# Second attention step by chunks of queries, the output projection inside it, and the next sequence's normalisation spread out

### What does this kernel compute?

```python
xn = layernorm(x)
# attention reads layernorm(xn) (weights ln_w, ln_b); 16 heads of 64
q, k, v = l2norm(xa @ Wq + bq), l2norm(xa @ Wk + bk), xa @ Wv + bv
state = q
for _ in range(2):
    att = softmax(state @ k.T)          # per head
    state = att @ v
s = xn + state @ Wo + bo
# feed-forward reads t = rmsnorm(xn) * norm_w
w = top2_softmax(t @ gate_w.T)          # 8 experts
h1[e] = t @ w1.T + 2 * (t @ a1[e].T) @ b1[e].T        # h3 alike
out = sum_e w[e] * ((silu(h1[e]) * h3[e]) @ w2.T + 2 * low_rank_e)
result = x + s * silu(out)
```

### What does the change do?

- Units of step 1 go by chunks of queries (all eight head pairs of one chunk, then the next). The half output projections of a chunk (128 tokens x 512 columns) run inside later units, one in each of 24 units; eight are left for the end of the step. The normalised input, the projection and the bias are added on VectorE, in the buffer that x was loaded to, and it is stored from there.
- The squared lengths of all 16 heads of a chunk are summed into one tile by eight matmuls with selecting weights; Ln and Exp run once for a chunk, 4 times for a sequence instead of 32. The shift is then a matmul over 32 rows, four of them (two tiles) issued in a row.
- The normalisation of the next sequence: the scales of all its tiles are taken at once; per tile, one pass on ScalarE and three on VectorE, at other places of the eight slices; the logits are copied at the start of a slice and not at its end.
- The first eight key and query projections are woven into the value stage. The value weights are kept in HBM as bf16 for the second sequence; x of the first sequence has 7 buffers, not 8; some feed-forward buffers change places, and inputs of the feed-forward stage are loaded during step 1.

```diff
+def unit_of(step, u):
+    return (u // NQ, u % NQ) if step == 0 else (u % NPAIR, u // NPAIR)
 def norm_at(t):
-    n = NU * step + u - NU + 1
-    return n if c == 8 and 0 <= n < NU else None
+    if c == 8 and step == 0 and u == NU - 2:
+        return 0
+    if c == 8 and step == 1 and u in (2, 4, 6):
+        return u // 2
+def proj_at(t):
+    return u - NPAIR if step == 1 and c == 12 and u >= NPAIR else None
+def early_jobs(b, i):
+    if b == 0:
+        if i == NT:
+            return [6, 7]
+        if i >= 4 and i % 4 < 2:
+            return [2 * (i // 4) - 2 + i % 4]
+        return []
+    if i == 0:
+        return [0, 1]
+    return [i // 2 + 1] if i % 2 == 0 and i <= 12 else []
...
# TensorE: the shift and the norm
-                        mm = e.matmul(pair(r)[:, 512 * h:512 * (h + 1)], negc[rows, :], nrm[u % 2][rows, :],
+            def shifts(t):
+                p, ch = unit_of(1, t // NT % NU)
+                for k in range(2):
+                    for h in range(2):
+                        rows = slice(64 * k + 32 * h, 64 * k + 32 * h + 32)
+                        col = 2 * p + h
+                        mm = e.matmul(pair(rot["S", b, t + k])[:, 512 * h:512 * (h + 1)],
+                                      negsel[rows, col:col + 1].to_broadcast([32, 128]), nrm[ch][rows, :],
+                                      start=False, stop=True)
+                    mm.then_inc(s_mm, 1)
...
-                e.matmul(pair(r)[:, 0:512], bd, sqb[n % 2], start=True, stop=True).then_inc(n_mm, 1)
+                for p in range(NPAIR):
+                    mm = e.matmul(pair(r)[:, 0:512], selsum[:, 128 * p:128 * (p + 1)], sq8[p],
+                                  start=(p == 0), stop=(p == NPAIR - 1))
...
# TensorE: the tile loop of the two steps
+                if d is not None:
+                    out_claim(d)
+                    out_project(d, 0)
                 if t + 2 < NX:
                     sims(t + 2)
                 if j is not None and j < NJ:
                     project(j, 1)
+                if d is not None:
+                    out_project(d, 1)
                 if t + 3 < NX:
                     sims(t + 3)
+                if NU * NT <= t + 2 < NX:
+                    shifts(t + 2)
                 values_sum(t)
                 values_sum(t + 1)
-            for i in range(NT):
-                r = rot["D", b, i]
...
+            for d in range(NU - NPAIR, NU):
+                out_claim(d)
+                out_project(d, 0)
+                out_project(d, 1)
...
# ScalarE
-            e.activation(nxb, xt[b][i % nx_of[b]], AF.Copy, scale=s3b[b][:, i:i + 1]).then_inc(l_nx, 1)
+            e.activation(x, x, AF.Identity, scale=s3b[b][:, i:i + 1], bias=nm3b[b][:, i:i + 1]).then_inc(l_np, 1)
...
-                e.activation(dx[i % 3], dx[i % 3], AF.Identity, scale=tvb[b][:, 3 * i:3 * i + 1],
-                             bias=nmrb[b][:, i:i + 1]).then_inc(d_xn, 1)
...
-                    if fl % 8 == 3:
+                    if fl % 8 == 1:
                         experts_in(b + 1, fl // 8)
...
# VectorE
+            for u in range(NU):
+                if u >= NPAIR:
+                    out_half(u - NPAIR)
                 unit_out(1, u)
...
+                if b + 1 < NB and fl % 8 == 7:
+                    logits_out(b + 1, fl // 8)
...
-                        if fl % 8 == 1:
-                            normalise_a(b + 1, i)
-                        if fl % 8 == 2:
-                            normalise_c(b + 1, i)
-                        if fl % 8 == 3:
-                            normalise_b(b + 1, i)
-                        if fl % 8 == 7:
-                            logits_out(b + 1, i)
+                    if b + 1 < NB and fl % 8 in (0, 2, 3):
+                        next_norm(b + 1, fl // 8, (0, None, 1, 2)[fl % 8])
```

More of the change, by code:

```diff
@@ L76, in rotation_order @@
                     use("S", b, t2)
-        for i in range(NT):
-            use("D", b, i)
+        for d in range(NU - NPAIR, NU):
+            use("D", b, d)
         for fl in range(NQ * NF + LAG):
@@ L146, in build_program @@
     nmrb = [sb(f"nmr{b}", [128, NT], F32) for b in range(NB)]
+    nm3b = [sb(f"nm3{b}", [128, NT], F32) for b in range(NB)]
     def region(name, nbytes):
@@ L196, in build_program @@
     rq = [r4(28672 + 2048 * n, 512, F32) for n in range(2)]
-    nrm = [r4(32768 + 1024 * n, 512, BF16) for n in range(2)]
-    lnt = r4(34816, 512, F32)
+    nrm = [r4(32768 + 1024 * n, 512, BF16) for n in range(NQ)]
+    lnt = r4(36864, 512, F32)
+    selsum = r4(38912, NPAIR * 128, BF16)
+    sq8 = [r5(20480 + 1024 * n, 512, BF16) for n in range(NPAIR)]
     wo = r0(0, ND * D, BF16)
@@ L254, in build_program @@
     w_cv = sem("w_cv")
-    x_ld = [sem(f"x_ld{n}") for n in range(8)]
+    x_ld = [sem(f"x_ld{n}") for n in range(7)]
     xs_ld = [sem("xs_ld0"), sem("xs_ld1")]
@@ L296, in build_program @@
     d_xn = sem("d_xn")
+    d_pre = sem("d_pre")
+    sel_ld = sem("sel_ld")
     d_mm = sem("d_mm")
     d_res = sem("d_res")
-    s_st = [sem("s_st0"), sem("s_st1")]
+    s_st = [sem(f"s_st{n}") for n in range(3)]
     nx_ld = [sem("nx_ld0"), sem("nx_ld1")]
@@ L457, in scaled @@
                 dst = (kb, qb)[kind]
+                if b >= 1 and j == 1:
+                    for n in range(4):
+                        e.wait_ge(out_st[n], 16 * 4 * b)
+                    e.wait_ge(z_f, NT * b)
                 e.wait_ge(j_rs, NJ * b + j + 1)
@@ L460, in scaled, with job_out @@
                                 ALU.mult).then_inc(j_out, 1)
[L462 to L467, removed]
+            def job_out(j):
                 if j < NJ:
@@ L471, in pool_program @@
                     scaled(j - 1)
-                if j >= 8 and j % 8 == 0 and j // 8 + 1 < NPAIR:
+            half = ND * D // 2
+            if b == 0:
+                e.wait_ge(x_ld[1], 16)
+                for h in range(2):
+                    e.dma_start(out=wv[:, half * h:half * (h + 1)], in_=wv_h[:, half * h:half * (h + 1)]
+                                ).then_inc(wv_ld, 16)
+                for i in range(NT):
+                    e.wait_ge(l_np, i + 1)
+                    e.wait_ge(t_mm, 2 * i)
+                    if i == 0:
+                        e.wait_ge(c_rows, 48)
+                    e.tensor_tensor(nxb, xt[0][i % 7], nwbc, ALU.mult).then_inc(l_nx, 1)
+                    if i == 2:
+                        slices_in(0)
+                        slices_in(1)
+                        e.dma_start(out=selsum, in_=ss_h).then_inc(sel_ld, 16)
+                    for j in early_jobs(0, i - 2):
+                        job_out(j)
+                for j in early_jobs(0, NT):
+                    job_out(j)
+            else:
+                e.wait_ge(w_cv, 16 * 41)
+                for h in range(2):
+                    e.wait_ge(o_mm, NFQ * b - KG * (1 - h))
+                    e.dma_start(out=wv[:, half * h:half * (h + 1)], in_=wvb[:, half * h:half * (h + 1)]
+                                ).then_inc(wv_ld, 16)
+                    if h == 0:
+                        e.wait_ge(h_act, 2 * NFQ * b)
+                        slices_in(0)
+                        slices_in(1)
+                e.wait_ge(rr_s, NQ * b)
+                e.dma_start(out=selsum, in_=ss_h).then_inc(sel_ld, 16)
+                for j in range(8):
+                    job_out(j)
+            for j in range(8, NJ + 1):
+                job_out(j)
+                if j % 8 == 0 and j // 8 + 1 < NPAIR:
                     e.wait_ge(j_mm, NJ * b + j)
                     slices_in(j // 8 + 1)
-                if b == 0 and 8 <= j < 48:
+                if b == 0 and j < 48:
                     f = j - 8
@@ L483, in pool_program @@
                         e.dma_start(out=w2b[g], in_=w2_h[:, KG * D * g:KG * D * (g + 1)]).then_inc(w_cv, 16)
[L485 to L499, removed]
+                if b == 0 and j == 48:
+                    e.dma_start(out=wvb, in_=wv_h).then_inc(w_cv, 16)
+            e.wait_ge(j_mm, NJ * (b + 1))
+            e.dma_start(out=wo, in_=wo_h).then_inc(wo_ld, 16)
+            for ch in range(NQ):
+                if ch >= 1:
+                    e.wait_ge(n_mm, NQ * b + ch)
+                for p in range(NPAIR):
+                    q = qb[:, S * p + 512 * ch:S * p + 512 * (ch + 1)]
+                    e.wait_ge(a_fin, 2 * NU * b + NQ * p + ch + 1)
+                    e.tensor_tensor(sq8[p], q, q, ALU.mult).then_inc(n_sq, 1)
+            e.wait_ge(w_cv, 16 * 41)
             e.wait_ge(av_mm, NX * (b + 1))
@@ L564, in values @@
             mm.then_inc(v_mm, 1)
-        e.wait_ge(c_dve, 2)
+        e.wait_ge(c_dve, 1)
         e.wait_ge(c_id, 16)
         for b in range(NB):
[L570 to L582, removed]
             def project(j, half):
@@ L602, in claim, with early @@
                     e.wait_ge(ws_ld[kind][p % 2], 16 * (4 * b + p // 2 + 1))
+                if j < 8:
```

(125 more changed lines are left out.)

374 lines of the change are left out of this document (173 added, 201 removed).

### Where does the old version spend its time?

How to read it: one execution, slowest core, us unless ns; L and a number is a source line. 1 busy time by engine, 2 the same in 40 slices (tenths; PEclk the granted TensorE clock), 3 DMA queues, 4 the chain that set the end, 5 groups by cost and what they waited for, 6 DMA issues and landing times.

```text
span 4730.9 us, 77303 instructions; the slowest of 8 cores (4673.4 to 4730.9 us)
## 1 busy us (share of the span) xinstructions
PE 4241.5 (90%) x25216; PEld 1651.9 (35%) x25216; DVE 2366.3 (50%) x3004; ACT 2669.8 (56%) x3176; POOL 589.8 (12%) x758
## 2 busy tenths in 40 slices
PE   5888889999978989988888888899999899999998
PEld 2322222333323434444333222223333234444443
DVE  7444443333336666766662444432333366666676
ACT  4688889999952222222124888899999621111121
POOL 0222221000000101101002222210000001000000
PEclk9999999999989999999999999999999999999999
DMA  5244701000056354544440000000000364545353
GB/s 146 43 69 73 95 3 32 15 15 19 19 134 180 132 176 134 165 158 144 156 137 17 5 10 5 6 19 1 1 1 1 93 208 139 180 143 188 129 193 121
DMA packets 105593, 414.81 MB, mean 88 GB/s; under 512 B 15616, under 2 KB 15616, under 8 KB 95488
## 3 DMA queue, kind: packets, MB, share of 16 engines
q0 software_dynamic: 61472, 285.06, 22.2%
q1 hardware_dynamic: 43744, 124.81, 8.9%
HBM read 413.32 MB, written 70.78 MB: 102 GB/s over the span
## 4 chain that ended last, share of the span: by engine, by line
PE 67%; issue 10%; DVE 10%; DMA 6%; ACT 6%; DVEq 0%; ACTq 0%; POOL 0%; SPq 0%; POOLq 0%
PE ps L717 17%; PE ps L625 9%; PE ps L644 8%; PE ps L748 8%; PE ps L649 7%; PE ps L589 4%; PE ps L632 4%; ACT r L850 3%; DMA out<-r 2%; DMA r<-x 2%; PE ps L723 2%; PE ps L732 2%; DVE r L1058 2%; DVE r L1056 2%; PE ps L763 2%
## 5 line engine op out<-in xcount | busy, mean ns | idle before, releaser
L850 ACT ACTIVATE r<-ps 128x1024 bf16<-128x1024 f32 x2048 | 1949.9, 1032 | 197.6 <-PE ps L625 125.9
L717 PE MATMUL ps<-r 128*128 128x512 bf16 x4096 | 954.3, 387 | 96.4 <-DVE r L1163 45.1
L625 PE MATMUL ps<-r 64*128 64x512 bf16 x4096 | 760.2, 382 | 96.9 <-ACT r L850 79.6
L649 PE MATMUL ps<-r 128*64 128x512 bf16 x4096 | 794.9, 380 | 57.1 <-DVE r L1058 57.1
L644 PE MATMUL ps<-r,ones 128*64 128x512 bf16 x4096 | 816.0, 391 | 32.7 <-DVE r L1056 21.5
L889 ACT ACTIVATE r<-ps 128x512 f32<-128x512 f32 x256 | 152.9, 597 | 902.3 <-PE ps L723 900.2
L717 PEld LDWEIGHTS ps<-r 128*128 128x128 bf16 x4096 | 404.7, 100 | 601.2 <-issue 146.2
L1056 DVE COPY r<-ps 128x512 f32<-128x512 f32 x128 | 88.5, 691 | 1048.3 <-PE ps L649 1048.3
L748 PE MATMUL ps<-r 128*128 128x512 bf16 x2048 | 487.9, 381 | 0.9 <-DVE r L1128 0.8
L893 ACT ACTIVATE r<-ps 128x512 f32<-128x512 f32 x256 | 152.9, 597 | 538.4 <-PE ps L763 524.4
L644 PEld LDWEIGHTS ps<-r,ones 128*64 128x64 bf16 x4096 | 242.1, 107 | 573.2 <-issue 501.2
(11 more groups left out here) (115 smaller groups left out, 3574.9 us busy)
## 6 DMA issues: line engine op xcount, KB each, us to landing
r<-wfb POOLq DMA_DIRECT2D x256, 608.0 KB, 4.4
r<-w2b POOLq DMA_DIRECT2D x64, 1024.0 KB, 7.0
r<-x SPq DMA_DIRECT2D x96, 512.0 KB, 6.2
wfb<-wf POOLq DMA_DIRECT2D x32, 608.0 KB, 7.6
ssp<-r SPq DMA_DIRECT2D x32, 512.0 KB, 4.9
r<-ssp SPq DMA_DIRECT2D x32, 512.0 KB, 7.9
out<-r SPq DMA_DIRECT2D x32, 512.0 KB, 4.7
w2b<-w POOLq DMA_DIRECT2D x8, 1024.0 KB, 17.7
```

The costliest lines, as they stand in the source:

```text
L625: mm = e.matmul(pair(r)[:, 512 * h:512 * (h + 1)], kb[rows, S * p + 128 * c:S * p + 128 * (c + 1)], qb[rows, S * p + 512 * ch:S * p + 512 ...
L649: mm = e.matmul(acc[0][64 * h:64 * h + 64, :], vb[:, D * c + 128 * p + 64 * h:D * c + 128 * p + 64 * h + 64], att[t % 4][:, 512 * h:512 * ...
L717: e.matmul(pair(r)[:, 512 * br:512 * (br + 1)], w[:, D * br + 128 * c:D * br + 128 * (c + 1)], nx[n][:, :, c, :], start=(c == 0), stop=False)
L850: e.activation(att[t % 4], pair(r), AF.Exp).then_inc(pair_free[r % 3], 2)
```

### What were the times without the change?

| what | value |
|---|---|
| timed runs, median (lowest to highest of 3) | 4926.39 us (4746.92 to 4958.6) |
| profiled execution: its time, span of the slowest core | 4732.42 us, 4730.9 us |
| spans of the eight cores | 4673.4 to 4730.9 us |
| busy: PE, DVE, ACT, POOL | 4241.5, 2366.3, 2669.8, 589.8 us |
| chain that ended last, by engine | PE 67%, issue 10%, DVE 10%, DMA 6%, ACT 6% |
| on that chain: transfer of x, from 1364.55 us | 30.18 us |
| on that chain: first long run of L717 in each feed-forward stage | from 1454.65 and 3837.64 us |
| step 0, first sequence, 400 to 600 us: PE and ACT busy | 178.23 and 175.18 us |
| feed-forward, first sequence, 1800 to 2000 us: PE and DVE busy | 178.08 and 129.77 us |

### What happened to the run time?

New time over old: 0.9763, so faster.

The changed kernel took 4630.81 us (median of 4 runs, 4626.99 to 4631.9); the kernel before, run beside it, has a lowest time of 4738.33 us. Executions in which the four cores of one die showed a lower granted clock and a longer span than the other four are left out of the comparisons here, and where an experiment had no other execution, only its four undisturbed cores are used. The ratio is 0.9763, with a 95% interval of 0.9739 to 0.9786: faster by 2.4%.

The account below looks back on a forecast made before the run. It took ScalarE to set the pace of the second attention step. Four terms of about 50, 140, 50 and 50 us summed to 290 us off 4732 us, about 4440; it predicted 4450 us, range 4350 to 4640.

Parts of the forecast that it names:

- ScalarE sets the pace: Second attention step: ScalarE, busy 93.12 of 100 us, is the limit, so fewer length activations take 69 us off.
- waits that the old norms caused: Second attention step: ScalarE's waits from the old length computation go away, about 30 us set against the projections' stall.
- 1 us of stall for a half projection: Second attention step: each of 48 half projections, holding one of three PSUM pairs, stalls it 1 us, 48 us in all.
- Step 1 as a whole: Second attention step: activations saved, less the half projections' stalls net of old waits, give about 50 us off.
- The projection stage: After the last exponential: about 97 and 83 us shrink to eight half projections and first weights, 140 us off.
- The first feed-forward stage: Matmuls wait 43.5 us for the logits' copy, transposes 45.0 us for VectorE; earlier places give back perhaps 50 us.
- The projections woven into the value stage: Value stage: weaving projections in saves about 25 us per sequence, 50 us in all.
- The way to the other side: Second attention step: 32-row shift matmuls not side by side, TensorE limits by 0.38 us a tile, near 4900 us; slower: 0.05.

### Why was the prediction wrong?

It forecast 4450 us, from a sum of 290 us off 4732, and the kernel took 4630.81 us, about 110 us less than before. The way was right, the size was not. That the time lies inside the range of 4350 to 4640 us is luck: its upper end had been set by the spread of the timed runs of before, and not by a term that could fail.

**The main cause of the outcome.** The change takes 109 us from the stage between the last exponential and the feed-forward (167.4 us in both sequences before, 58.0 after) and 70 us from the first feed-forward stage, and pays 64 us back in attention step 1, which grew from 558 to 590 us in each sequence, and 15 us at the start; the other stages together are some 10 us longer. Step 1 grew because each of 24 half projections per sequence costs its whole 1.86 us there: units without one take 16.78 us, units with one 18.64 us. With all projections put back behind step 1, that step fell to 546 us; with half of a projection's matmuls left out, the cost of one fell to 1.00 us.

**The step that failed: "ScalarE sets the pace" in step 1.** By it, every microsecond of Ln and Exp taken off ScalarE would come off the step: 69 us, and 30 us more for waits that the old norms caused, for which no row of the profile stood. It was read from ScalarE's busy 93.12 of 100 us and its 1032 ns for an exponential. But the records of activations overlap at their ends: in the kernel before, six exponentials without a wait between them took 5.62 us, 0.90 to 0.95 us from start to start, where six of 1032 ns would be 6.19, and with the shift matmuls left out of the changed kernel a unit took 14.95 us, 0.93 us for each tile. The unit of before took 17.46 us, so ScalarE had 2.5 us of room in it, of which the lengths' Ln and Exp filled 1.23 us. TensorE was nearly as full, with 1.95 us for two tiles, 15.6 us for 16: neither engine alone set the pace.

In the changed kernel a plain unit takes 16.78 us, and the run without the shift matmuls shows that the shifts hold it there. The lengths taken off ScalarE and the shifts put four in a row thus brought 17.46 - 16.78 = 0.68 us for a plain unit, not 1.23 (no run separates the two), and each of the three sums of squared lengths that fall in step 1 costs its unit 2.65 us (19.43 against 16.78). With all projections behind it, step 1 took 546.7 and 545.4 us against 558.1 and 558.7 before: 25 us off in both sequences, where 99 had been forecast.

**The term that was mis-sized: 1 us of stall for a half projection.** No number of the profile carried it. It is 1.86 us, about all the time that it takes of TensorE, since the projection stands ahead of the scores of two tiles and of the shifts that both tiles wait for; ScalarE is idle 1.96 us at that place. That makes 88 us in both sequences where 48 had been forecast. With the shift matmuls left out it still cost 1.53 us, so the shifts make it only a little worse; that the limit is how far TensorE can run ahead on three pairs of PSUM banks is not shown, since no run changed their number. Step 1 as a whole was forecast at 50 us off and came to 64 us on: 114 us of the 180 that are missing, about 74 by the lengths and 40 by the projections.

**The projection stage, forecast 140 us off, measured 109.** The mechanism was right: TensorE had a hole while x and the results were moved, and it is gone. The forecast took 97 and 83 us for the stage in the two sequences and left 40 of these 180 us; cut at the last exponential and the first large feed-forward matmul it was 88.2 and 79.2 us, and 30.3 and 27.7 us are left. The projections moved are what empties the stage: put back, it lasted 88.7 and 84.1 us. Net of what step 1 pays, that move is worth 26 us by the stages (35 us between the two kernels' times).

**The first feed-forward stage, forecast 50 us off, measured 70.** The forecast named two waits, 43.5 us of the main matmuls for the logits' copy and 45.0 us of the transposes for VectorE, and took 50 us of them. The second was misread: all 45.0 us lie in the first 190 us of the kernel and none in this stage, so the 50 us were no price of what the change does here. The copy of the logits alone does it: put back to the end of its slice, with the rest of the new normalisation kept, the stage took 1001.6 us on four cores, against 1004.3 before and 932.8 after on the same cores. The waits for it were 53 us before (43.5 for the main matmuls, 9.5 for those of the low-rank experts), and yet the stage gave 70. TensorE's idle time in the stage fell by 48 us in the median of the cores (114 to 66); its busy time also fell, by 21 us (888 to 868), for the same matmuls. The granted clock rose from 0.967 to 0.986 of full speed (2.4 GHz) meanwhile. The trace has the levels 1.00 and 0.50 alone, so by these means about 66 us of the stage stood at 1.2 GHz before and 26 us after; 40 us fewer at half the clock are, by this estimate, about 20 us of work. With the copy put back the clock was 0.964 to 0.973 again. No run changed the clock alone.

**The projections woven into the value stage, forecast 50 us off, measured 17 us on.** No row stood behind the 25 us that were forecast for each sequence. In the first sequence the change has 7 buffers for x and not 8, so that the load ahead of each store in SyncE's queue waits for a product one tile later; the store sits behind it, and ScalarE waits 56.8 us for stores instead of 18.5. (That the buffer made this wait is read from the code; no run has the eighth buffer back.) With the stores put ahead of the loads the wait was 17.1 us, about that of before, and the first exponential started at 159.3 us instead of 189.5 (174.6 before), so 15 us of the forecast 25 were there. In the second sequence nothing came (109.6 and 111.6 us): TensorE's idle time in that stage was 18 to 23 us on the eight cores before and is 20 to 24 us after. But it is now mostly one wait, 17.18 us on the slowest core and 13.2 to 16.8 on the others (TensorE, then VectorE, changed kernel):

```profile
2409.84 0.58 PE L653 MATMUL ps<-r,bds 128*128 128x512 bf16 x1 [17.18 <-POOL r L484]
```

```profile
2402.62 1.22 DVE L1308 TENSOR_TENSOR r<-ps,r 128x1024 f32<-128x1024 f32 x1
...
2407.70 0.74 DVE L1105 TENSOR_SCALAR r<-ps,bqks 128x512 f32<-128x512 f32 x1
```

The first projections now stand ahead of the values on TensorE, and the sum for the first of them (L653) needs GpSimd's square of a copy on VectorE (L1105), which comes only when VectorE is done with the last outputs of the first sequence (L1308 and the gate behind it). Before, the values came first there; they waited 8.1 us for VectorE on the slowest core and did not need that copy. No run moved these projections back.

**The way to the other side** that was named, shift matmuls of 32 rows that do not run side by side, did not happen: four took 0.40 us together. What it would have led to did come in part: the shifts do hold the pace of step 1, by their place in the order.

### What carries over to other kernels?

Where two engines both look busy in a stage, take the pace of each from the spacing of its own starts when nothing else waits, before one is called the limit: a unit took 17.46 us where ScalarE alone needed 14.95 for its exponentials and 1.23 for the lengths. Work that is put into a loop of two engines with few buffers between them can cost its whole time, as 1.86 us did here; price it from the matmuls' own time in the trace. Before a wait of the profile is counted for a stage, ask in which stretch of time it lies: the 45.0 us lay in another. In SyncE's program a store behind a load inherited the load's wait: with the stores ahead the stage took 159.3 us and not 189.5.

### What did the runs show of the hardware?

One of VectorE's operations on a single column took 1144 ns in the mean while GpSimd worked on the product in the changed kernel (first row), 152 ns before (second), and 382 ns with the product moved to VectorE (third), from 40 to 190 us, in the kernel before to 150 us. Groups by line of the three kernels:

```profile
L1045 DVE TENSOR_TENSOR s<-tv 128x1 f32<-128x1 f32 x13 | 14.9, 1144 | 0.0
```

```profile
L945 DVE TENSOR_TENSOR s<-tv 128x1 f32<-128x1 f32 x13 | 2.0, 152 | 0.0
```

```profile
L1040 DVE TENSOR_TENSOR s<-tv 128x1 f32<-128x1 f32 x13 | 5.0, 382 | 0.0
```

The Trainium skill, "SBUF — State Buffer", section "Who interferes with whom", says that an operation of VectorE with two SBUF inputs contends with one of GpSimd that reads SBUF, and that the later one is blocked. The rows agree with it: the operation has two SBUF inputs, the product takes 2441 ns, and the mean falls when the product leaves GpSimd. How much the operation pays depends on when the two meet: with the product on GpSimd and only the stores moved it was 480 ns. It cost little time here: with the product on VectorE, which then has one pass more, the stage ended at 185.3 us instead of 189.3 on the same four cores.

TensorE takes about 0.1 us more for each change between matmuls of 32, 64 and 128 rows, or of 64 and 128 columns, than for a step between two of one shape (0.32 against 0.21 to 0.24 us): in a loop of two tiles in 2.03 us, three changes are 0.3 us.
